# Keys in two strips of 64 rows, transposed and plain score fills issued in turn, expert slots in four pieces

## What was changed

The keys of two heads now share one tile of 128 rows, as the queries do, and every score matmul of a head reads its strip of 64 rows of both. The zeroed half and its memset are gone, and ScalarE copies a stack of keys whole, where it copied two halves. `fill_both` issues the blocks of a transposed fill of one strip in turn with those of a plain fill of the other strip, after waiting for both banks; the mask matmuls follow. The second and third plain fill of a head change places, and VectorE's maxima follow that order. The two halves of an expert slot become four pieces at different places between the fills, with the table read of each expert's offset beside its own matmuls, and the ScalarE and VectorE work of the slots is moved accordingly.

```diff
         QT = sb("QT", [P, PAIRS, SEQ], F32R)
-        KT = sb("KT", [P, HEADS, SEQ], F32R)
+        KT = sb("KT", [P, PAIRS, SEQ], F32R)
         V = sb("V", [P, TILES, HEADS, HD + 1])
         probs = sb("probs", [P, PROB_BUFS, PROBS])
...
         def _(pe):
             mm = nc.tensor.matmul
 
+            def strip(h):
+                return slice(STRIP * (h % 2), STRIP * (h % 2 + 1))
+
+            def max_rows(b, p):
+
+                f = s_at(p, S_FILLS - 1)
+                wait(pe, s_used, b, f - 1)
+                pe.wait_ge(m_ready.sem, m_ready.at(b, p + 1))
+                for t in range(TILES):
+                    ins = nc.tensor.transpose(ps_s[:, f % 2, t * P:(t + 1) * P], mt[:, t, :], idn[:])
+                ins.then_inc(s_filled.sem, 1)
+
             def fill_s(b, p, k):
-
-                f = s_at(p, k)
-                wait(pe, s_used, b, f - 1)
-                bank = ps_s[:, f % 2, :]
-                if k == S_FILLS - 1:
-                    pe.wait_ge(m_ready.sem, m_ready.at(b, p + 1))
-                    for t in range(TILES):
-                        ins = nc.tensor.transpose(bank[:, t * P:(t + 1) * P], mt[:, t, :], idn[:])
-                else:
-                    h = 2 * p + 1 - k // 3
-                    for qt, at, n in (((3, 0, SEQ),), ((2, 0, 3 * P),), ((0, 0, 2 * P), (1, 2 * P, 2 * P)))[k % 3]:
-                        mm(bank[:, at:at + n], QT[:, p, qt * P:(qt + 1) * P],
-                           KT[:, h, 0:n], start=True, stop=False, skip_group_check=True)
-                    for lo, hi, n in (((3 * P, SEQ, P),), ((2 * P, 3 * P, P),), ((0, 2 * P, 2 * P), (3 * P, SEQ, P)))[k % 3]:
-                        ins = mm(bank[:, lo:hi], idn_h[:], mask_h[:, 0:n], start=False, stop=True, skip_group_check=True)
-                ins.then_inc(s_filled.sem, 1)
-
-            def fill_t(b, h, k):
-
-                f = h * T_FILLS + k
-                if k == 0 and h % 2 == 0:
-                    pe.wait_ge(s_used.sem, s_used.at(b, s_at(h // 2, S_FILLS - 1) + 1))
-                wait(pe, exp_done, b, f - 1)
-                bank = ps_t[:, f % 2, :]
-                p = h // 2
-                for kt, at, q0 in (((0, 0, 0),), ((3, 2 * P, 2 * P), (1, 0, P)), ((2, 0, 2 * P),))[k]:
-                    ins = mm(bank[:, at:at + SEQ - q0], KT[:, h, kt * P:(kt + 1) * P],
-                             QT[:, p, q0:SEQ], start=True, stop=True)
-                ins.then_inc(t_filled.sem, 1)
+                fill_both(b, None, (p, k))
+
+            def fill_both(b, t_fill, s_fill):
+
+
+                t_blocks, s_blocks = (), ()
+                if t_fill is not None:
+                    h, k = t_fill
+                    f = h * T_FILLS + k
+                    if k == 0 and h % 2 == 0:
+                        pe.wait_ge(s_used.sem, s_used.at(b, s_at(h // 2, S_FILLS - 1) + 1))
+                    wait(pe, exp_done, b, f - 1)
+                    t_bank, t_rows, t_pair = ps_t[:, f % 2, :], strip(h), h // 2
+                    t_blocks = (((0, 0, 0),), ((3, 2 * P, 2 * P), (1, 0, P)), ((2, 0, 2 * P),))[k]
+                if s_fill is not None:
+                    p, k = s_fill
+                    f = s_at(p, k)
+                    wait(pe, s_used, b, f - 1)
+                    s_bank, s_rows = ps_s[:, f % 2, :], strip(2 * p + 1 - k // 3)
+                    s_blocks = (((3, 0, SEQ),), ((0, 0, 2 * P), (1, 2 * P, 2 * P)), ((2, 0, 3 * P),))[k % 3]
+                for i in range(max(len(t_blocks), len(s_blocks))):
+                    if i < len(t_blocks):
+                        kt, at, q0 = t_blocks[i]
+                        t_last = mm(t_bank[:, at:at + SEQ - q0], KT[t_rows, t_pair, kt * P:(kt + 1) * P],
+                                    QT[t_rows, t_pair, q0:SEQ], start=True, stop=True)
+                        if i + 1 == len(t_blocks):
+                            t_last.then_inc(t_filled.sem, 1)
+                    if i < len(s_blocks):
+                        qt, at, n = s_blocks[i]
+                        mm(s_bank[:, at:at + n], QT[s_rows, p, qt * P:(qt + 1) * P], KT[s_rows, p, 0:n],
+                           start=True, stop=False, skip_group_check=True)
+                if s_fill is not None:
+                    for lo, hi, n in (((3 * P, SEQ, P),), ((0, 2 * P, 2 * P), (3 * P, SEQ, P)), ((2 * P, 3 * P, P),))[k % 3]:
+                        ins = mm(s_bank[:, lo:hi], idn_h[:], mask_h[:, 0:n], start=False, stop=True, skip_group_check=True)
+                    ins.then_inc(s_filled.sem, 1)
 
...
-            def gate_up(q):
+            def gate_up(q, j):
 
                 k = DUO_PART[q]
                 if q == 0:
                     pe.wait_ge(experts_in.sem, 64)
                 i = q - FIRST_DUO[k]
-                offsets[q] = [pe.value_load(table_i[0:1, k % 2, 0:1, 2 * i + j:2 * i + j + 1].rearrange("p a n -> p (a n)"),
-                                            min_val=0, max_val=(EXPERTS - 1) * EXPERT_W) for j in range(2)]
+                at = table_i[0:1, k % 2, 0:1, 2 * i + j:2 * i + j + 1].rearrange("p a n -> p (a n)")
+                offsets[q, j] = pe.value_load(at, min_val=0, max_val=(EXPERTS - 1) * EXPERT_W)
                 pe.wait_ge(ht_ready.sem, q + 1)
-                for j in range(2):
-                    for c in range(KC):
-                        ins = mm(ps_m[q % 2][:, j * GATE_UP:(j + 1) * GATE_UP], hT[:, q % 2, KC * j + c, :],
-                                 w_exp[:, bass.ds(offsets[q][j] + c * GATE_UP, GATE_UP)], start=c == 0, stop=c == KC - 1)
-                ins.then_inc(gu_done.sem, 1)
+                for c in range(KC):
+                    ins = mm(ps_m[q % 2][:, j * GATE_UP:(j + 1) * GATE_UP], hT[:, q % 2, KC * j + c, :],
+                             w_exp[:, bass.ds(offsets[q, j] + c * GATE_UP, GATE_UP)], start=c == 0, stop=c == KC - 1)
+                if j == 1:
+                    ins.then_inc(gu_done.sem, 1)
...
             def slot_a(q):
-                if not first_duo(q):
-                    a_transposes(q - 1)
-                gate_up(q)
+                slot_piece(q, 0)
+                slot_piece(q, 1)
 
             def slot_b(q):
-                if not last_duo(q):
-                    x_transposes(q + 1)
-                if not first_duo(q):
+                slot_piece(q, 2)
+                slot_piece(q, 3)
+
+            def slot_piece(q, i):
+                if i == 0:
+                    if not first_duo(q):
+                        a_transposes(q - 1)
+                    gate_up(q, 0)
+                elif i == 1:
+                    gate_up(q, 1)
+                elif i == 2:
+                    if not last_duo(q):
+                        x_transposes(q + 1)
+                elif not first_duo(q):
                     down(q - 1)
...
                 for p in range(PAIRS):
                     h0, h1, ahead = 2 * p, 2 * p + 1, p + 2 < PAIRS
                     slots = PAIR_SLOTS.get((b, p), [])
-                    fill_t(b, h0, 0)
-                    if ahead:
-                        fill_s(b, p + 2, 0)
+                    def step(h, k):
+                        fill_both(b, (h, k), (p + 2, T_FILLS * (h % 2) + k) if ahead else None)
+
+                    step(h0, 0)
                     if slots:
-                        slot_a(slots[0])
-                    fill_t(b, h0, 1)
+                        slot_piece(slots[0], 0)
                     if p + 1 < PAIRS:
-                        fill_s(b, p + 1, 6)
+                        max_rows(b, p + 1)
+                    step(h0, 1)
+                    if slots:
+                        slot_piece(slots[0], 1)
                     if len(slots) == 2:
                         slot_b(slots[0])
-                    if ahead:
-                        fill_s(b, p + 2, 1)
-                    fill_t(b, h0, 2)
-                    if ahead:
-                        fill_s(b, p + 2, 2)
+                    step(h0, 2)
                     if p and p % 2 == 0:
                         values(b, p // 2 - 1, 0)
-                    if ahead:
-                        fill_s(b, p + 2, 3)
                     if p + 1 == PAIRS and b < LAST:
                         pe.wait_ge(s_used.sem, s_used.at(b, PAIRS * S_FILLS))
                         h1_transposes(b + 1)
-                    fill_t(b, h1, 0)
-                    if ahead:
-                        fill_s(b, p + 2, 4)
+                    step(h1, 0)
                     if p and p % 2 == 0:
                         values(b, p // 2 - 1, 1)
                     if len(slots) == 2:
-                        slot_a(slots[1])
+                        slot_piece(slots[1], 0)
                     elif slots:
-                        slot_b(slots[0])
-                    fill_t(b, h1, 1)
-                    if ahead:
-                        fill_s(b, p + 2, 5)
-                    fill_t(b, h1, 2)
+                        slot_piece(slots[0], 2)
+                    step(h1, 1)
```

(70 more changed lines are left out.)

## The program it belongs to

```python
h = _layernorm(x) * (1 + ca) + sa
qkv = h @ w_qkv                                   # x: 16 x 512 x 256, w_qkv: 256 x 768
Q, K = apply_rope(Q), apply_rope(K)
attn = jnp.einsum('bqhd,bkhd->bhqk', Q, K) * scale
attn = softmax(jnp.where(causal, attn, NEG_INF))
x = x + ga * (jnp.einsum('bhqk,bkhd->bqhd', attn, V).reshape(B, S, dim) @ w_proj + b_proj)
h = _layernorm(x) * (1 + cb) + sb
combine = _route(h, router_weight, router_bias)   # four of 16 experts per token
for e in range(16):
    out = out + combine[:, e:e+1] * ((silu(h @ w_gate[e].T) * (h @ w_up[e].T)) @ w_down[e].T)
x = x + gb * out
```

## The kernel as it stood

| what | value |
| --- | --- |
| time, median of three runs | 2581.77 us (2580.98 to 2583.71) |
| profiled execution, its own time | 2578.72 us |
| its span in the profile | 2576.6 us |
| TensorE matmul, busy | 1992.1 us, 77% |
| TensorE weight load, busy | 1421.3 us, 55% |
| VectorE, busy | 1429.2 us, 55% |
| ScalarE, busy | 1078.1 us, 42% |
| GpSimd, busy | 936.9 us, 36% |
| granted TensorE clock, mean | 0.9 of full speed |

### Its profile

The page is one execution under the profiler, slowest core; times in us unless marked ns, Lnnn a source line. Parts: engine busy times, 40 slices in busy tenths (PEclk is TensorE's granted clock), DMA queues, the critical chain, the costliest instruction groups (busy, mean ns, idle before and its releaser), DMA issues. The chain is left out here.

```text
span 2576.6 us, 37494 instructions
## 1 busy us (share of the span) xinstructions
PE 1992.1 (77%) x11408; PEld 1421.3 (55%) x11408; DVE 1429.2 (55%) x3538; ACT 1078.1 (42%) x2164; POOL 936.9 (36%) x1307
## 2 busy tenths in 40 slices
PE   5878787778887978888888879788887878467710
PEld 3554555546666665656666666656665655355500
DVE  3655657574646555475647565574747575523322
ACT  3334444434444444535444445435444444133300
POOL 2114233231222313144343434353343435434467
PEclk9889798979999999989998999889998999789965
DMA  4010101121212212143322222142322223355533
GB/s 182 1 42 33 41 28 55 34 70 62 91 50 78 70 56 73 37 135 93 101 90 93 83 94 89 56 140 86 109 83 94 85 88 97 110 156 178 179 118 115
DMA packets 172240, 223.86 MB, mean 87 GB/s; under 512 B 21872, under 2 KB 151552, under 8 KB 170512
## 3 DMA queue, kind: packets, MB, share of 16 engines
q1 hardware_dynamic: 147472, 154.33, 18.9%
q0 software_dynamic: 24576, 67.14, 8.1%
HBM read 129.03 MB, written 100.75 MB: 89 GB/s over the span
## 5 line engine op out<-in xcount | busy, mean ns | idle before, releaser
L941 ACT ACTIVATE probs<-ps_t 128x512 f32<-128x512 f32 (+1 forms) x768 | 395.6, 526 | 557.4 <-PE ps_t L561 554.9
L546 PE MATMUL ps_s<-KT,QT 128*128 128x256 f32 (+2 forms) x1024 | 380.4, 418 | 136.9 <-DVE mmax L1184 59.7
L561 PE MATMUL ps_t<-QT,KT 128*128 128x256 f32 (+2 forms) x1024 | 380.4, 421 | 25.4 <-ACT probs L941 25.3
L611 PE MATMUL ps_m<-w_exp,hT 128*128 x1280 | 327.3, 400 | 79.7 <-issue 76.7
L1711 POOL DMA_INDIRECT sorted_x<-h_tok,place_u x256 | 251.0, 981 | 356.5 <-DVE place_u L1473 285.2
L1184 DVE TENSOR_REDUCE mmax<-ps_s 128x1 f32<-128x512 f32 (+1 forms) x512 | 313.7, 618 | 67.6 <-PE ps_s L549 66.7
L1688 POOL TENSOR_SCALAR_AFFINE_SELECT probs<-probs 128x384 f32<-128x384 f32 x256 | 135.2, 528 | 575.6 <-ACT probs L941 575.0
L546 PEld LDWEIGHTS ps_s<-KT,QT 128*128 128x128 f32 x1024 | 203.6, 215 | 234.7 <-DVE mmax L1184 84.5
L611 PEld LDWEIGHTS ps_m<-w_exp,hT 128*128 128x128 f32 x1280 | 238.1, 196 | 136.7 <-issue 108.6
L1215 DVE SCALAR_TENSOR_TENSOR gt<-gt,ps_m 128x256 f32<-128x256 f32 x160 | 66.9, 418 | 395.2 <-ACT gt L955 395.2
L1727 POOL DMA_INDIRECT yg<-sorted_y,row_y x256 | 251.2, 981 | 90.6 <-issue 65.2
(11 more groups left out here) (174 smaller groups left out, 3049.9 us busy)
## 6 DMA issues: line engine op xcount, KB each, us to landing
xs<-sorted_x SPq DMA_DIRECT2D x320, 128.0 KB, 2.0
sorted_y<-ye SPq DMA_DIRECT2D x160, 256.0 KB, 2.1
x_in<-x SPq DMA_DIRECT2D x16, 512.0 KB, 4.4
x<-x SPq DMA_DIRECT2D x16, 512.0 KB, 3.9
x_dram<-x SPq DMA_DIRECT2D x16, 512.0 KB, 5.3
sorted_x<-zeros SPq DMA_DIRECT2D x64, 128.0 KB
xc<-x_dram SPq DMA_DIRECT2D x64, 128.0 KB, 2.2
y<-xc SPq DMA_DIRECT2D x64, 128.0 KB, 2.0
```

The costliest lines, as they stand in the source:

```text
L546: mm(bank[:, at:at + n], QT[:, p, qt * P:(qt + 1) * P], KT[:, h, 0:n], start=True, stop=False, skip_group_check=True)
L561: ins = mm(bank[:, at:at + SEQ - q0], KT[:, h, kt * P:(kt + 1) * P], QT[:, p, q0:SEQ], start=True, stop=True)
L611: ins = mm(ps_m[q % 2][:, j * GATE_UP:(j + 1) * GATE_UP], hT[:, q % 2, KC * j + c, :], w_exp[:, bass.ds(offsets[q][j] + c * GATE_UP, GATE_ ...
L941: nc.scalar.activation(probs[:, h % PROB_BUFS, at:at + n], ps_t[:, f % 2, 0:n], ACT.Exp, scale=SCALE)\
```

## Measured

Slower: a run takes 1.1% more time than it did.

The changed kernel takes 2611.46 us, median of four runs (2606.12 to 2612.85), against 2581.38 us of the kernel before beside it: ratio 1.0114, 95% interval 1.0096 to 1.0131. It is 30 us slower; 2467 us was forecast.

The account below looks back on a forecast made before the run. The prediction took TensorE to set the pace where the change acts. From 2582 us it took 77 us for overlapping score matmuls and 38 us for whole key copies, giving 2467 us, range 2385 to 2560.

Parts of the forecast that it names:

- TensorE sets the pace, and a transposed and a plain block run at once: Attention pairs: sixteen score blocks cost about 3.4 us per pair; different row halves let two overlap, at best saving 1.7 us.
- Half of the best saving in score matmuls, 0.8 us per pair, 77 us: Attention pairs: half of the 1.7 us best saving counted, for six of eight pairs in 16 batches, 77 us.
- ScalarE's whole copies save 38 us in the tails: Tails: whole key copies shorten the first score fill's wait and a rounding, about 1.2 us each, 16 times, 38 us.
- The slot pieces, with each table read beside its own matmuls, count nothing: Expert slots: pieces spread the slots and halve what stands behind one expert-table read; counted as nothing.
- The way to the other side is that strips don't overlap, because each change of rows drains the array, 2717 us: Attention pairs: twelve 64/128-row changes at 0.15 us cost 173 us against 38 gained, 2717 us; chance of slower 0.13.
- Joint waits would let VectorE's maxima hold TensorE more: Attention fills: each joint fill waits for a free score bank and a free transposed bank; a reason to count only half.

## Afterwards

### Why the prediction was wrong

The main cause. Score matmuls on 64 rows leave TensorE at the low clock for long stretches of the attention stages (mean granted clock 0.79, against 0.92 with the strips alone taken back), and at full clock they gain little or lose. With the strips alone taken back, and the rest of the change kept, the kernel took 2527.6 us against 2611.5 us with them and 2581.4 us before. The strips lengthen the attention stages by 137 us (1162 against 1025), and give 45 us back in the tails, where keys are copied whole. Here 1.00 is TensorE's full clock of 2.4 GHz, and 0.50 the low one of 1.2 GHz.

The clock is seen best in one kernel on equal work. Windows of the changed kernel: columns are the stretch, its us, busy us (and instructions) of TensorE, its weight loads, VectorE, ScalarE and GpSimd, the granted clock, then DMA. The first two are pairs without slots in the same sequence, the next two pairs with one slot, the last the pair with two.

```profile
318.50:326.00 7.50, 7.31 (x28) 3.58 (x29) 4.92 (x9) 3.12 (x7) 5.39 (x8) 0.50 0.20 70
336.70:342.20 5.50, 4.66 (x28) 2.47 (x29) 4.76 (x10) 3.12 (x6) 3.67 (x5) 1.00 0.14 49
1292.60:1302.00 9.40, 9.40 (x48) 6.09 (x48) 5.49 (x11) 4.44 (x10) 5.42 (x8) 0.80 0.16 57
1310.30:1318.00 7.70, 7.70 (x48) 4.95 (x48) 5.18 (x11) 4.30 (x9) 5.42 (x8) 1.00 0.19 69
1334.60:1351.70 17.10, 17.10 (x81) 10.71 (x80) 4.99 (x15) 6.94 (x15) 6.20 (x10) 0.72 0.21 62
```

The same view of the kernel with the strips alone taken back, pairs with no slot, one slot and two slots:

```profile
319.00:324.90 5.90, 5.03 (x28) 3.22 (x29) 4.80 (x10) 3.13 (x6) 4.67 (x7) 1.00 0.19 67
1269.60:1276.80 7.20, 7.20 (x46) 5.79 (x47) 5.15 (x11) 3.97 (x9) 5.29 (x8) 1.00 0.20 73
1293.90:1305.10 11.20, 11.12 (x82) 8.00 (x81) 4.47 (x14) 6.62 (x15) 5.65 (x9) 1.00 0.32 96
```

At 1.00 a plain pair with strips is a little shorter, 5.5 against 5.9 us; at 0.50 it is 7.5. A pair with a slot is longer even at 1.00, 7.7 against 7.2, and at 0.80 it is 9.4. The pair with two slots takes 17.1 us at 0.72 and 12.8 us in the sequences of the changed kernel that have it at 1.00, against 11.2. In the tenth sequence, 75.7 against 66.6 us, the clock thus costs (9.4 - 7.7) + (17.1 - 12.8) = 6.0 of the 9.1 us, and the strips at full clock the rest. In the third, which has no slots, 63.7 against 55.3 us, the second, third and fifth pairs took 7.5, 10.7 and 11.5 us below full clock; the same kinds of pair with strips take 5.7, 8.3 and 8.3 us at 1.00, in other sequences or with work added. That is 1.8 + 2.4 + 3.2 = 7.4 us lost to the clock, of a difference of 8.4. That the clock is a cause and no by-product was shown from outside: with six 128-row matmuls added before each plain fill at the end of the tails, the first two pairs of the third sequence fell from 7.5 us at 0.50 to 5.8 and 5.7 us at 1.00, their strips unchanged. The whole was not faster for it (2609 us), since the added work lengthened the tails by 45 us while the attention stages became 39 us shorter.

The Trainium skill, page "TensorE: Matmul & The Clock Gate", section "What's actually happening", has the clock set by how busy TensorE has lately been, with the throttled state as the default. The two levels are in this trace, and the added 128-row matmuls raised the clock. But busy time as the profile counts it does not tell the level: TensorE was busy 7.31 of 7.50 us at 0.50, and 4.66 of 5.50 at 1.00.

Point by point:

- **TensorE sets the pace, and a transposed and a plain block run at once.** The first half held in pairs with slots (busy 7.70 of 7.70 us at 1.00) and at the low clock (7.31 of 7.50); a plain pair at 1.00 leaves it idle for part of the time (4.66 of 5.50). The second half held. The timeline of the changed kernel, TensorE's matmuls alone, in a pair with a slot at full clock (start us, us, engine, line, tiles, count) has both blocks of a step start together, at 1314.20:

```profile
1313.19 1.08 PE L627 MATMUL ps_m<-w_exp,hT 128*128 x4
1314.20 0.39 PE L569 MATMUL ps_t<-QT,KT 64*128 64x256 f32 x1
1314.20 0.44 PE L575 MATMUL ps_s<-KT,QT 64*128 64x384 f32 x1
1314.58 0.23 PE L579 MATMUL ps_s<-mask_h,idn_h 128*128 128x128 bf16 x1
1314.74 0.50 PE L569 MATMUL ps_t<-QT,KT 64*128 64x512 f32 x1
```

- **Half of the best saving in score matmuls, 0.8 us per pair, 77 us.** This is the step that failed: in place of 77 us saved, the strips made the attention stages 137 us longer. It failed in two ways. It took the clock for given, which is the larger part, told above; and it thought that half of the overlap would be kept. The same place with the strips alone taken back, same view:

```profile
1272.53 1.08 PE L627 MATMUL ps_m<-w_exp,hT 128*128 x4
1273.26 0.47 PE L569 MATMUL ps_t<-QT,KT 128*128 128x256 f32 x1
1273.56 0.34 PE L575 MATMUL ps_s<-KT,QT 128*128 128x384 f32 x1
1273.74 0.23 PE L579 MATMUL ps_s<-mask_h,idn_h 128*128 128x128 bf16 x1
1273.78 0.47 PE L569 MATMUL ps_t<-QT,KT 128*128 128x512 f32 x1
```

From the first block to the mask, the strips take 1314.58 - 1314.20 = 0.38 us and the padded keys 1273.74 - 1273.26 = 0.48: 0.10 us saved. From the expert matmuls to the next score block the strips lose, 1.01 against 0.73 us, and from the mask to the next block, 0.16 against 0.04. The timeline of the weight loads shows where the delay lies; first the changed kernel's:

```profile
1313.13 0.73 PEld L627 LDWEIGHTS ps_m<-w_exp,hT 128*128 128x128 f32 x4
1314.20 0.18 PEld L569 LDWEIGHTS ps_t<-QT,KT 64*128 64x128 f32 x1 [0.33 <-issue]
1314.20 0.18 PEld L575 LDWEIGHTS ps_s<-KT,QT 64*128 64x128 f32 x1
```

And with the strips alone taken back:

```profile
1272.47 0.73 PEld L627 LDWEIGHTS ps_m<-w_exp,hT 128*128 128x128 f32 x4
1273.23 0.19 PEld L569 LDWEIGHTS ps_t<-QT,KT 128*128 128x128 f32 x1
1273.45 0.19 PEld L575 LDWEIGHTS ps_s<-KT,QT 128*128 128x128 f32 x1
```

The padded load follows at once, under the expert matmuls that still run; the load of 64 rows comes 0.33 us later, when these are nearly through, and waits for no other engine. What the overlap earns in a step goes at its two ends. Over all steps that ran at 1.00 the medians are like this one: from the first block to the mask the strips save 0.06 us with two blocks and 0.13 with four; a score block comes 0.28 us later behind four expert matmuls and 0.12 later behind a mask. In sum over the kernel, at either clock: before mask loads and before loads of transposed blocks the loader idles 204.8 and 209.9 us for nothing that the profile shows ("issue"), against 96.6 and 116.9 us with the strips taken back. For each load, the line of the changed kernel comes first, then that with the strips taken back (loads, busy us, mean ns, idle before and the largest releaser):

```profile
L579 PEld LDWEIGHTS ps_s<-mask_h,idn_h 128*128 128x128 bf16 x1024 | 82.6, 102 | 208.0 <-issue 204.8
L579 PEld LDWEIGHTS ps_s<-mask_h,idn_h 128*128 128x128 bf16 x1024 | 89.3, 110 | 136.4 <-issue 96.6
L569 PEld LDWEIGHTS ps_t<-QT,KT 64*128 64x128 f32 x1024 | 206.0, 225 | 264.6 <-issue 209.9
L569 PEld LDWEIGHTS ps_t<-QT,KT 128*128 128x128 f32 x1024 | 210.1, 208 | 179.8 <-issue 116.9
```

The Trainium skill, page "TensorE: Matmul & The Clock Gate", Part 3, section "The mechanism", has matmuls in different row groups overlap; the trace agrees, with both starting at 1314.20.

- **ScalarE's whole copies save 38 us in the tails.** The tails went from 1040 to 1004 us, 36 us, but the agreement is partly luck, a sum of two effects. The stretch from the start of a tail to its first plain fill, which holds the copies, fell from 53.7 to 49.6 us (means of 15; 53.9 with the strips alone taken back), 61 us in all. The rest of the tail, where the plain fills are now on strips, rose from 15.7 to 17.3 us, 25 us in all.

- **The slot pieces, with each table read beside its own matmuls, count nothing.** Wrong to the good side. With the strips taken back, the change is worth 54 us. A pair with one slot takes 7.2 us where it took 9.7 before, and TensorE's idle time before the gate and up matmuls falls from 79.7 to 14.9 us in all (13.1 with the strips). The lines of the kernel before and of that with the strips taken back:

```profile
L611 PE MATMUL ps_m<-w_exp,hT 128*128 x1280 | 327.3, 400 | 79.7 <-issue 76.7
L627 PE MATMUL ps_m<-w_exp,hT 128*128 x1280 | 337.9, 399 | 14.9 <-issue 13.2
```

The gain lies where slots stand. The first four attention stages hold none, and there the kernel with the strips taken back takes 221 us against 215 before; in the other twelve it takes 804 against 850.

- **The way to the other side is that strips don't overlap, because each change of rows drains the array, 2717 us.** It had the side right, at a chance of 0.13, and for the most part by luck. Strips do overlap. Changes of rows do cost time, 0.12 or 0.28 us where a score block follows a mask or an expert matmul, against 0.15 assumed from a wait in a kernel that has no such changes. But a pair at full clock does not lose the 1.8 us of twelve changes: a plain one is 0.4 us shorter, one with a slot 0.5 us longer. That the array drains is not shown; what shows is a later weight load. The larger part, the clock, was in no sentence, though the page of the kernel before has slices at 0.7 and 0.8.

- **Joint waits would let VectorE's maxima hold TensorE more.** They don't decide: the kernel that keeps them, with padded keys, has the shortest attention stages of all that were measured, 1025 us.

Left open in part is why two other kernels lose so much more, the kernel before with nothing but the strips and the whole copies (2752 us) and the changed kernel with both fills of a step in one strip (2794 us). Their lower clocks in the attention stages (0.76 and 0.73) go with it, and single pairs say which part is whose. In the first, a plain pair takes 5.9 us at 1.00, as before the change, and 8.4 at 0.50, and a pair with one slot 10.2 us at 1.00 against 9.7, so most of its loss goes with the clock. In the second, pairs are longer at equal clock too, 9.1 against 7.5 us of the changed kernel at 0.50 and 8.7 against 7.7 at 1.00, so the lost overlap has a part. Why their clocks are lower was not found. What the array must do to be granted the high clock was not sought.

### What to carry to other kernels

Before cutting a padded matmul into strips that run side by side, look at the granted clock in that stretch: work saved in the array can be paid back at half the clock, and the profile's busy time will not warn of it. Strips want company of their own kind: where a score block followed a mask addition or a slot's expert matmuls, the delay took back what the overlap had given (0.12 or 0.28 us lost, 0.06 to 0.13 saved). And make a compound change in parts: here one part was worth 54 us and the other cost 84 on top of it.

### What the runs showed of the hardware

- TensorE, busy for all of a 9.1 us pair of score matmuls on 64 rows, stayed at a granted clock of 0.50; in the same kernel a pair with expert matmuls of 128 rows in it had 1.00.
- Adding 128-row matmuls just before the attention pairs raised the clock of the first pair from 0.50 to 1.00 and made it faster, 7.5 to 5.8 us.
- At full clock a weight load for 64 rows takes as long as one for 128, 0.18 to 0.19 us.
- Two score blocks in different strips of 64 rows started together, at 1314.20 us; in the same strip they started 0.20 us apart.
- A 64-row block started 0.28 us later behind four 128-row expert matmuls than a 128-row block did (1.01 against 0.73 us after the first of them).
